# VectorE scales gathered rows by numbers copied to a PSUM bank, and TensorE's unread products share the first message bank

## The reference, cut to the stage of the change

The program runs four graph networks one after the other on 3,125 nodes and 50,000 edges. The change lies in the third. Its inputs there are the node rows `s`, `v`, four numbers of each edge and a small network over eight edge features.

## Time and profile before

| | |
|---|---|
| time, median of 3 runs | 3173.78 us |
| span of the profiled execution | 3165.0 us |
| first and last gather issue of the stage | 2361.32 and 2863.70 us |
| first and last scan of the stage | 2388.5 and 2883.8 us |
| in the stretch from 2520 to 2620 us: PE, DVE, ACT, POOL busy | 100.00, 85.20, 53.05, 76.21 us |
| granted clock in that stretch, DMA share | 1.00, 0.64 |
| VectorE `scale`, 128x512, mean | 665 ns |

### The profile page before, as it was taken

How to read it: one execution, slowest core, us unless ns; L and a number is a source line. 1 busy time by engine, 2 the same in 40 slices (tenths; PEclk the granted TensorE clock), 3 DMA queues, 4 the chain that set the end, 5 groups by cost and what they waited for, 6 DMA issues and landing times. The chain is left out here.

```text
span 3165.0 us, 51293 instructions
## 1 busy us (share of the span) xinstructions
PE 2398.3 (76%) x14692; PEld 1849.4 (58%) x14692; DVE 1987.4 (63%) x4496; ACT 1495.4 (47%) x3063; POOL 1997.0 (63%) x1899
## 2 busy tenths in 40 slices
PE   1678894888886477886778888444869999996886
PEld 1455663666665344654678777434655666664775
DVE  6764444777776574443677777473437888886344
ACT  0133443777776343443455555342434555553444
POOL 5467886777777677886777777573017777774000
PEclk9975557999999575655899999756879999997898
DMA  9959996777766458999798888564826666662753
GB/s 296 243 213 400 388 394 209 205 206 200 206 199 164 93 107 334 397 371 315 229 282 274 280 278 276 159 139 148 241 81 180 192 193 194 194 193 82 264 189 115
DMA packets 510327, 721.75 MB, mean 228 GB/s; under 512 B 123693, under 2 KB 393716, under 8 KB 484192
## 3 DMA queue, kind: packets, MB, share of 16 engines
q1 hardware_dynamic: 223840, 427.67, 39.2%
q0 software_dynamic: 107568, 158.76, 20.5%
q10 hardware_dynamic: 178656, 132.04, 13.1%
HBM read 334.61 MB, written 383.69 MB: 227 GB/s over the span
## 5 line engine op out<-in xcount | busy, mean ns | idle before, releaser
L1728 POOL DMA_INDIRECT att_rows<-table,kvrow x784 | 745.6, 951 | 263.7 <-issue 233.6
L2395 POOL DMA_INDIRECT msg_rows<-rows,msg_src x392 | 384.1, 980 | 259.3 <-DMA msg_src<-in_src_pt 140.1
L1464 POOL DMA_INDIRECT matrix<-count,place x294 | 460.8, 1567 | 89.5 <-issue 89.5
L1751 PE MATMUL att_pq<-wide,att_near 128*128 x1568 | 338.6, 299 | 184.4 <-DVE att_prod L1976 97.7
L1530 DVE COPY tab_part<-tab_bank 128x512 f32<-128x512 f32 x400 | 257.5, 686 | 315.6 <-DMA table<-tab_part 270.0
L1751 PEld LDWEIGHTS att_pq<-wide,att_near 128*128 128x128 f32 x1568 | 249.9, 200 | 214.9 <-issue 212.7
L1577 PE MATMUL tab_bank<-wk,tab_kv 32*128 32x256 f32 x1600 | 335.2, 638 | 44.4 <-DVE tab_part L1530 42.8
L1549 ACT ACTIVATE tab_part<-tab_bank 128x512 f32<-128x512 f32 x400 | 217.1, 594 | 286.7 <-DMA table<-tab_part 251.2
L1753 PE MATMUL att_pq<-wide,att_far 128*128 x1568 | 318.2, 286 | 0.0
L1577 PE MATMUL tab_bank<-wv,tab_kv 32*128 32x256 f32 x1600 | 306.2, 573 | 0.0
L1976 DVE TENSOR_TENSOR att_prod<-att_rows,att_pq 128x512 f32<-128x512 f32 x196 | 134.3, 685 | 222.7 <-DMA att_rows<-table,kvrow 222.1
(11 more groups left out here) (465 smaller groups left out, 5510.6 us busy)
## 6 DMA issues: line engine op xcount, KB each, us to landing
table<-tab_part SPq DMA_DIRECT2D x200, 1024.0 KB
att_sums<-att_out ACTq DMA_DIRECT2D x98, 528.0 KB
gcn_cells<-matrix SPq DMA_DIRECT2D x50, 808.0 KB
att_sums<-att_out ACTq DMA_DIRECT2D x98, 272.0 KB
att_message<-in_ea_rows SPq DMA_DIRECT2D x98, 256.0 KB
msg_hidden<-hidden SPq DMA_DIRECT2D x196, 128.0 KB
sums<-msg_out ACTq DMA_DIRECT2D x98, 256.0 KB
nb_cells<-matrix SPq DMA_DIRECT2D x25, 808.0 KB
```

The source lines that it names most:

```text
L1464: nc.gpsimd.indirect_dma_start(D.matrix, place, K.count[:, col:col + 1], None, compute_op=ALU.add).then_inc(added[b % BLOCKS], 16)
L1728: nc.gpsimd.indirect_dma_start(rows[g % RR][:, j, :], None, D.table, bass.IndirectOffsetOnAxis(ap=K.kvrow[:, t:t + 1], axis=0)).then_inc(r ...
L1751: nc.tensor.matmul(pq[g % 2][:, j * P:(j + 1) * P], near[g % RE][:, j, :], queries[:, bass.ds(window[j], 1), :].rearrange("p t d -> p (t d ...
L2395: nc.gpsimd.indirect_dma_start(rows[g % RR][:, j, :], None, D.rows, bass.IndirectOffsetOnAxis(ap=src[:, t:t + 1], axis=0)).then_inc(rows_i ...
```

```diff
--- before.py
+++ after.py
@@ -2335,7 +2335,7 @@
 
 
 
-    RR, RS, RO = 8, 8, 6
+    RR, RS, RO, LOT = 8, 8, 6, 8
     with Stage(nc, tag) as s:
         rows_in = [s.sem(f"rows_in{k}") for k in range(RR)]
         hidden_in, out_y_in = ([s.sem(f"{x}{k}") for k in range(RS)] for x in ("hidden_in", "out_y_in"))
@@ -2343,6 +2343,7 @@
         indexed, loaded, ones_set, dimmed, scaled, turned, upcopied, radial, multiplied, mapped, graded, added, scanned, turned_back, copied = (
             s.sem(x) for x in ("indexed", "loaded", "ones_set", "dimmed", "scaled", "turned", "upcopied", "radial", "multiplied",
                                "mapped", "graded", "added", "scanned", "turned_back", "copied"))
+        numbered = s.sem("numbered")
         a3 = s.sb("a3", [P, P])
         src = s.sb("src", [P, TILES], I32)
         edge = s.sb("edge", [P, G, J, 5])
@@ -2360,7 +2361,7 @@
         pr = [s.ps(f"pr{k}") for k in range(2)]
         pm = [s.ps(f"pm{k}") for k in range(2)]
         pback = s.ps("pback")
-        idle = s.ps("idle")
+        numbers = s.ps("numbers", (P, LOT * J * 4))[:, :].rearrange("p (g j c) -> p g j c", j=J, c=4)
         sums = D.sums.rearrange("(g j p) d -> g p j d", j=J, p=P)
         block = s.block()
 
@@ -2426,13 +2427,14 @@
             turn(1)
             weigh(0)
             for g in range(G):
-
+                if g >= 1:
+                    pe.wait_ge(added, g)
                 for j in range(J):
-                    nc.tensor.matmul(idle[:, j * P:(j + 1) * P], K.ident[:, :], K.all_ones[:, :], start=True, stop=True)
-                for n, free in enumerate((added, graded)):
+                    nc.tensor.matmul(pm[0][:, j * P:(j + 1) * P], K.ident[:, :], K.all_ones[:, :], start=True, stop=True)
+                for n in range(2):
                     pe.wait_ge(multiplied, 2 * g + n + 1)
-                    if g >= 1:
-                        pe.wait_ge(free, g)
+                    if g >= 1 and n == 1:
+                        pe.wait_ge(graded, g)
                     nc.tensor.matmul(pm[n][:, :], down[n][:, :], prod[n][:, :], start=True, stop=True).then_inc(mapped, 1)
                 if g + 1 < G:
                     weigh(g + 1)
@@ -2492,11 +2494,17 @@
 
             def scale(g):
                 dve.wait_ge(rows_in[g % RR], 16 * J * (g // RR + 1))
+                if g % LOT == 0:
+                    n = min(LOT, G - g)
+                    if g:
+                        dve.wait_ge(scaled, g)
+                    nc.vector.tensor_copy(numbers[:, 0:n, :, :], edge[:, g:g + n, :, 1:5]).then_inc(numbered, 1)
+                dve.wait_ge(numbered, g // LOT + 1)
                 if g >= 2:
                     dve.wait_ge(turned, 2 * (g - 1))
                 nc.vector.tensor_tensor(sc[g % 2][1][:, :, :].rearrange("p j (b c) -> p j b c", c=32),
                                         rows[g % RR][:, :, :].rearrange("p j (b c) -> p j b c", c=32),
-                                        edge[:, g, :, 1:5].unsqueeze(3).broadcast_to([P, J, 4, 32]), ALU.mult).then_inc(scaled, 1)
+                                        numbers[:, g % LOT, :, :].unsqueeze(3).broadcast_to([P, J, 4, 32]), ALU.mult).then_inc(scaled, 1)
 
             def weight(g, n):
                 dve.wait_ge(upcopied, 2 * g + n + 1)
```

## The result

The changed kernel takes 3193.8 us (median of 4 runs, 3192.73 to 3196.61) against 3173.78 us: 20.0 us slower, a ratio of 1.0067 with a 95% interval of 1.0052 to 1.0081. The profiled execution took 3192.73 us, its span 3191.0 us.

What follows compares the result with a forecast made beforehand. It took TensorE to bound the messages stage; a new wait of 0.23 us in 97 groups costs 22 us, the removed work pays little, giving 3194 us, 20 us or 0.6% slower, range 3183 to 3201 us.

Steps and rivals of the forecast that it cites:

- TensorE sets the pace: Messages stage: TensorE's unread products return each 5.13 us with no visible wait, while VectorE idles for TensorE's results.
- The wait closes a loop: Messages stage: the addition waits behind a VectorE product for TensorE's radial factors, so the delay returns each group, 97 x 0.23 = 22 us.
- The size of the step: Unread products, waiting for the first bank's addition, start at 3.19 instead of 2.96, 0.23 us later in each group.
- Its 0.15 us: Last group: the real product started 0.15 us after the addition's end, 2880.27 against 2880.12.
- The prediction's lower case: Unread products' new wait: if a started wait costs only some 0.05 us, the loss is 97 x 0.13 = 13 us.
- What was to be gained: GpSimd's gathers: one issue in four is longer where VectorE scales from SBUF; freed, up to 0.12 us a group saved.
- the rival with a gain of 12 us: GpSimd's issues set the 5.13 us; stage gains 98 x 0.12 = 12 us, kernel near 3162; faster by over 0.2%: 0.05.
- The copies: Messages stage, VectorE: the 13 copies of numbers fall into its idle time.

Runs made afterwards that it cites:

- the shared bank alone: Unread products put into the first message bank behind the early wait for the addition, scaling numbers still in SBUF, against the kernel before: 3195.94 us, ratio 1.0081.

## Why the prediction was right

**The outcome and its main cause.** The change made the kernel 20.0 us slower, 3193.8 against 3173.78 us; 3194 us had been predicted. The cause is the wait for VectorE's addition, which moved from behind the four unread products to in front of them. With that move alone, and the numbers still read from SBUF, the kernel was 0.81% slower (3195.94 us; the interval of the ratio is 1.0064 to 1.0098). With all of the change kept but the unread products in the second message bank, the loss was gone: ratio 1.0006 (0.9997 to 1.0016). VectorE has finished with that bank long before: in the kernel before, the multiplication that reads it ended at 2600.70 + 0.69 = 2601.39 us, the unread products began at 2602.96 us.

```profile
2600.70 0.69 DVE L2519 TENSOR_TENSOR msg_vec<-msg_pm,msg_out_y 128x512 f32<-128x512 f32 x1 [0.42 <-issue]
```

**TensorE sets the pace.** The prediction read this from back-to-back starts on TensorE, and from VectorE's waits for it. The second reading rests on these rows of the kernel before, where VectorE stands idle twice in a group (in brackets; the 0.36 us end with TensorE's radial factors):

```profile
2605.67 1.13 PE L2415 MATMUL msg_pr<-msg_hidden,msg_a 64*128 64x512 f32 x4
2605.83 0.69 DVE L2519 TENSOR_TENSOR msg_vec<-msg_pm,msg_out_y 128x512 f32<-128x512 f32 x1 [0.42 <-issue]
...
2606.89 0.69 DVE L2506 TENSOR_TENSOR msg_prod<-msg_pr,msg_un 128x512 f32<-128x512 f32 x1 [0.36 <-PE msg_pr L2415]
```

It holds. With a quarter of the gathers left out a group still took 5.13 us, with GpSimd waiting 1.7 us in each; with three unread products in each group of the changed kernel instead of four, its stage got 21.0 us shorter, about the length of 98 such products (98 x 0.22 = 21.6 us). GpSimd's unbroken row of issues before the change looked like that of a limiting engine, and was not.

**The wait closes a loop.** In the kernel before, TensorE did the unread products while VectorE was still adding, and only the real product needed the addition. Once they wait too, the loop runs from the radial factors through VectorE's product and its addition to the unread products, the real ones and the next radial factors. Each group then pays again: 97 waits and not one. The changed kernel's rows show the loop, from the radial factors to the next load of the unread products (the real products run from 2606.13 to 2607.94 us):

```profile
2607.94 1.13 PE L2416 MATMUL msg_pr<-msg_hidden,msg_a 64*128 64x512 f32 x4
...
2609.16 0.69 DVE L2514 TENSOR_TENSOR msg_prod<-msg_pr,msg_un 128x512 f32<-128x512 f32 x1 [0.36 <-PE msg_pr L2416]
...
2609.77 0.68 DVE L2533 TENSOR_TENSOR msg_total<-msg_pm,msg_vec 128x512 f32<-128x512 f32 x1
...
2610.50 0.97 PEld L2433 LDWEIGHTS msg_pm<-all_ones,ident 128*128 128x128 f32 x8 [0.21 <-DVE msg_total L2533]
```

**The size of the step.** The prediction took 0.23 us a group: 0.08 us for the addition's late end and 0.15 us from that end to a matmul's start. The group did grow by 0.24 us, from 5.13 to 5.37, but it is made up otherwise. The products started 0.06 us after the addition's end, not 0.15, so the later start is 0.08 + 0.06 = 0.14 us. The rest, 0.10 us, came behind their start: the distance from the unread products to the real ones grew from 0.89 to 0.99 us, and their weight load, which had begun 0.10 us ahead of them, now began with them. The prediction had no term for that load. Its 0.15 us was read from the last group, at a real product:

```profile
2880.24 0.30 PEld L2436 LDWEIGHTS msg_pm<-msg_prod,down 128*128 128x128 f32 x2 [0.21 <-issue]
2880.27 1.96 PE L2436 MATMUL msg_pm<-msg_prod,down 128*128 128x512 f32 x4
```

There the load began 0.12 us after the addition's end (2880.12) and the product 0.03 us later, so the row has neither part by itself as the unread products met it. That its 0.15 us comes so close to 0.06 + 0.10 us is in part luck. The prediction's lower case, 0.05 us for a started wait, was nearly right for the wait alone, and its sum, 97 x (0.08 + 0.05) = 13 us, would still have been too little, for want of the load. In the traces the stage grew by 24.2 us from first gather to last scan; the timed difference, 20.0 us with an interval of about 16 to 26 us, holds that.

**What was to be gained.** The prediction blamed the one longer gather issue of each group (1.07 against 0.95 us) on the scaling from SBUF, and offered up to 0.12 us a group if that went. This step was wrong, though of the forecast only the rival with a gain of 12 us hung on it. With the numbers in PSUM and a group of 5.13 us, one issue still took 1.07 or 1.08 us. With groups of 5.37 us it took 1.32 us in the median, with the numbers in PSUM as with them in SBUF. The issue that is longer is one that begins while the scan along the edges runs, and the scan has both its inputs in SBUF. Here it is in the changed kernel's timeline, in the group in which a copy of the numbers comes between the scan and the scaling:

```profile
2417.36 1.27 DVE L2539 TENSOR_TENSOR_SCAN msg_run<-same_sb,msg_run,msg_total 128x512 f32<-128x512 uint8 x1
...
2418.07 1.32 POOL L2396 DMA_INDIRECT msg_rows<-rows,msg_src  x1 [0.30 <-issue]
...
2418.55 0.27 DVE L2501 COPY msg_numbers<-msg_edge 128x128 f32<-128x128 f32 x1
...
2418.86 0.69 DVE L2505 TENSOR_TENSOR msg_sc<-msg_rows,msg_numbers 128x512 f32<-128x512 f32 x1
...
2419.88 0.69 DVE L2527 TENSOR_TENSOR msg_vec<-msg_pm,msg_out_y 128x512 f32<-128x512 f32 x1 [0.33 <-PE msg_pm L2438]
```

The scan ends at 2418.63, the issue at 2419.39, 0.76 us later, while the scaling is still running. In the groups without a copy the scaling follows the scan at once, and the issue ends 0.75 us after the scan too, so it follows the scan and not the scaling. In this trace 93 issues began inside a scan; they took 1.32 us in the median, and none that began outside the scans and scalings took over 1.0 us. That the scan is the cause rests on this coincidence in all six traces; no run took the scan away. The Trainium skill, "SBUF — State Buffer", section "Who interferes with whom", says that a VectorE instruction with two inputs in SBUF contends with a GpSimd instruction that reads SBUF, and one with at most one input there, outside the two-port modes, does not. A gather issue reads its row numbers from SBUF. The traces agree, by the 1.32 us issue that begins in a scan against 0.94 us for its neighbours.

**The copies.** They were expected to fall into VectorE's idle time, and did: VectorE idled 0.66 us of each group ahead of the multiplication of the second bank, and 0.33 us in the group shown above that holds a copy of 0.27 us. The products' pace stayed at 5.37 us.

## What to carry to other kernels

When a filler instruction (here an unread product) is to share a buffer with a real one, look at when that buffer is released within a round. Before the change the second bank's release came 1.57 us ahead of the filler (2602.96 - 2601.39), the first bank's 0.08 us behind it, and that difference decided between no loss and 20 us. A wait moved ahead of work in an engine's order can cost more than the lateness of what it waits for: here 0.24 us a group for 0.08 us of lateness, as the start of the waiting instruction took another 0.06 us and the weight load behind the wait lost its cover, 0.10 us. And an engine that never waits for a buffer need not be the one that sets the pace; leave out part of its work and see whether the group gets shorter.

## What the runs showed of the hardware

**GpSimd falls into step with VectorE.** GpSimd's four gather issues would take about 5.01 us a group without a longer one (4 x 0.947 + 4 x 0.305), less than TensorE's 5.13 us, yet in the kernel before it did not run ahead until it had to wait for buffers. One issue of each group began inside the scan and ended 0.75 us after the scan's end. It began 0.96 us into the scan and took 1.07 us in groups of 5.13 us, 0.71 us into it and 1.32 us in groups of 5.37 us. The longer issue made up just the difference to the group (3 x 0.944 + 1.32 + 4 x 0.305 = 5.37 us). The reading, which no run tested by itself: an issue that comes earlier meets more of the scan and takes longer, and so GpSimd settles at VectorE's pace. These long issues are slack taken up and no cost, for with a quarter of the gathers left out a group still took 5.13 us; without the rest of the profile the mean of 1038 ns against 978 reads like a slowdown of GpSimd by the change.

**The PSUM operand helps only where the scaling meets an issue by itself.** At the start of the stage, before the first scan, the scaling runs alone. Timeline of the kernel with the shared bank alone, numbers in SBUF, and below it of the changed kernel, numbers in PSUM:

```profile
2382.79 0.69 DVE L2498 TENSOR_TENSOR msg_sc<-msg_rows,msg_edge 128x512 f32<-128x512 f32 x1 [8.28 <-DMA msg_rows<-rows,msg_src]
...
2383.14 1.17 POOL L2395 DMA_INDIRECT msg_rows<-rows,msg_src  x1 [0.30 <-issue]
```

```profile
2370.83 0.69 DVE L2505 TENSOR_TENSOR msg_sc<-msg_rows,msg_numbers 128x512 f32<-128x512 f32 x1
...
2370.96 0.94 POOL L2396 DMA_INDIRECT msg_rows<-rows,msg_src  x1 [0.30 <-issue]
```

With the numbers in SBUF eight issues began within one of the first three scalings, in three traces. Seven of them took 0.94 to 1.45 us and ended 0.82 to 0.84 us after the scaling's end, the one shown among them; the eighth, which began 0.03 us after the scaling did, took 0.94 us, and that scaling 0.75 us instead of 0.69. With the numbers in PSUM there were again eight in three traces; all took 0.94 or 0.95 us, and seven of them ended only 0.30 to 0.74 us after the scaling. So one operand in PSUM spared GpSimd there, on the few instances that these traces have. In the steady state the scan comes directly ahead of the scaling, and the issue is longer anyway.

**A full busy share hides a wait.** TensorE counts as 100.00 us busy of 100 in the stretch from 2520 to 2620 us, before and after alike, though each changed group has 0.21 us in which the weight load waits. The matmuls' ends are modelled and overlap; the distance between starts, 5.13 and 5.37 us, is what showed the loss.
